# Each indirect DMA waits for the landing of an earlier one: a macaron block of routed feed-forward and attention

## The chip, the cores and the metric

The kernel runs on one core of a Trainium2 chip. The metric is the device time of one execution in microseconds. The time before is the median of three runs.

## The reference

Shapes: x is 16 batches x 512 tokens x 256 channels, float32. The block is feed-forward, attention, feed-forward, each with a residual:

```python
x = x + 0.5 * ffn(layernorm(x))
x = x + attention(layernorm(x))      # 16 heads of 16, ALiBi: first 8 heads causal, last 8 anti-causal
x = x + 0.5 * ffn(layernorm(x))

def ffn(x):                           # tokens flattened: 8192 rows of 256
    out = shared experts (2, middle 128): (silu(x wg) * (x wu)) wd
    weights, indices = top_k(softmax(x @ router_w), 2)     # of 16 routed experts, middle 64
    out += sum over the token's 2 experts of weight * (silu(x wg_e) * (x wu_e)) wd_e
```

## The kernel before

A routed expert works on its own tokens only. The kernel sorts tokens by expert through device memory: for every batch of 512 tokens POOL (GpSimd) issues eight indirect DMAs (4 tiles of 128 tokens x 2 choices) that *scatter* normalized rows of 1 KB from `xn` into `sorted_x`; the rows are then loaded in tiles of 256 by SP, run through the expert on PE, and stored into `sorted_y`; and eight indirect DMAs per batch *gather* the results from `sorted_y` into `y_tok` (or, late in the kernel, into the free halves of `q_stack` and `k_stack`), which VectorE adds to x with the token's weights (`combine`, L1637). Layer 0 is the first feed-forward and layer 1 the second. The batches of a layer are taken in groups (0 to 5 and 6 to 15 in layer 0; 0 to 6, 7 to 12 and 13 to 15 in layer 1); a group is sorted, run and gathered as a whole. So there are 2 x 16 x 8 scatters (`scatter`, L1725) and as many gathers (`fetch`, L1748), 512 in all.

Attention runs batch after batch, its 16 heads in 4 groups. PE makes the scores, ScalarE their exponentials into `p_buf` (L1336), POOL sets the masked triangles to zero (`mask`, L1782), and PE multiplies with the values (L1196). POOL also subtracts for the exact split of the shared experts' hidden values (`split`, hs_buf, L1755), takes a power for the norm (L1717), makes the third part of q and k (L1769), adds a bias (L1763) and scales the heads (L1788).

The order of all work on each engine is written out ahead of time by a planner. Each piece has a due time, a cost, the pieces that it needs and the buffers that it takes; `plan.run()` walks a model clock and gives every engine a fixed list, which it then executes in order with semaphore waits. For the planner a scatter number `n` of a batch needs scatter `n - d` "landed", a fetch likewise, where an indirect DMA occupies POOL for 1.25 and lands 2.2 later on the model clock; `d` comes from two functions:

```python
def apart_out(l, b):
    return 3 if l == 0 and b < GROUPS[0][0][1] else 2
...
def apart_back(l, b):
    return 3 if l == 1 and b >= Y_EARLY else 2
```

`GROUPS[0][0][1]` and `Y_EARLY` are both 6. The program that is built from this order does not wait for `n - d`: the first scatter of a batch waits for the positions, the others for nothing, and all eight count up one semaphore of their `xn` buffer (`sent`), all eight gathers one of their `y` buffer (`gathered`). Those who need a whole burst wait for the count of the last one: ScalarE before it writes the next batch into `xn` (L1268), SP before the first load of sorted rows of a group (L874) and before it fills the stack rows (L850), VectorE before it changes the positions (L1540), and VectorE before it combines (L1631).

Of the kernel before, what the change touches and what calls it, by code (L numbers as in the profile page):

```python
# [133 lines left out]

def y_buffer(l, b):
    return (b - Y_EARLY) % 5 if l == 1 and b >= Y_EARLY else 0

# [415 lines left out]
def build(nc, book, plan, a, out):  # L556
    ctx = ExitStack()
    with ctx:  # L558
# [144 lines left out]
        x_put = {(l, i): signal(f"x_put{l}{i}", 16) for l, n in ((0, 6), (1, 3)) for i in range(n)}  # L703
        x_got = {(l, i): signal(f"x_got{l}{i}", 16) for l in range(2) for i in range(3 if l == 0 else 2)}
        out_put = [signal(f"out_put{i}", 16) for i in range(2)]
        sent = [signal(f"sent{i}", 16) for i in range(6)]
        filled, filled_act = signal("filled", 16), signal("filled_act", 16)
        gathered = [signal(f"gathered{i}", 16) for i in range(5)]

        def all_sent(l, b):  # L710

            return sent[norm_buffer("ffn", l, b)].at(l, b, 2 * NT - 1)

        tx_in = [signal(f"tx_in{i}", 16) for i in range(7)]
        tw_in = [signal(f"tw_in{i}", 16) for i in range(9)]
        ty_put_sp, ty_put_act = ([signal(f"ty_put_{n}{i}", 16) for i in range(3)] for n in ("sp", "act"))
# [92 lines left out]
        def _(sp):  # L809
# [16 lines left out]
            def do(name, *of):  # L826
# [19 lines left out]
                elif name == "stack rows":  # L846

                    for b in EARLY:
                        sp.wait_ge(*x_put[0, b].at(b))
                        sp.wait_ge(*all_sent(0, b))  # L850
                        for d in range(ND):
                            sp.wait_ge(*xt_full.at("ffn", 0, b, d))
                    sp.dma_start(q_stack[6 * HD:ROWS_S, :, :], a["q_rows"]).then_inc(aug_in, 16)
# [8 lines left out]
                elif name == "tile x":  # L862
                    l, g, j = of
                    i = x_home(l, g, j)
                    if j == 0:
                        sp.wait_ge(*table_step.at(l, g, "row"))
                        sp.wait_ge(*filled.at(l, g, E - 2 if many_tiles(l, g) else E - 1))
                        if many_tiles(l, g):
                            sp.wait_ge(*filled_act.at(l, g, E - 1))
                        early_or_late(l, g)  # L870
                        if (l, g) == (0, 0):
                            sp.wait_ge(spare_in, 16 * len(ALL_GROUPS))
                        for b in sent_all(l, g):
                            sp.wait_ge(*all_sent(l, b))  # L874
                    if before["t_x", l, g, j]:
                        sp.wait_ge(*tx_full.at(*before["t_x", l, g, j][1:]))
                    row = sp.value_load(tile_i[l, g][j:j + 1, 1:2])
# [341 lines left out]
        def _(act):  # L1219
            def do(name, *of):  # L1220
# [37 lines left out]
                elif name == "norm":  # L1258
# [3 lines left out]
                    if before["xn", kind, l, b]:  # L1262
                        _, old_kind, old_l, old = before["xn", kind, l, b]
                        for d in range(ND):
                            act.wait_ge(*xt_full.at(old_kind, old_l, old, d))
                        if old_kind == "ffn":

                            act.wait_ge(*all_sent(old_l, old))  # L1268
                    for t in range(NT):
                        act.activation(to[:, t, :], x[:, t, :], ACT.Identity, bias=offset[kind][:, t:t + 1],  # L1270
                                       scale=rstd[kind][:, t:t + 1]).then_inc(*normal.step(kind, l, b, t))
# [107 lines left out]
        def _(dve):  # L1379
# [150 lines left out]
            def find(l, b):  # L1530

                def done(name, ins):
                    ins.then_inc(*find_step.step(l, b, name))
                    dve.wait_ge(*find_step.at(l, b, name))

                g = group_of(l, b)
                at = position[:, b].rearrange("p k t -> p (k t)")

                dve.wait_ge(*place_step.at(*newest["placed"], "position"))
                dve.wait_ge(*all_sent(l, b))  # L1540
                dve.wait_ge(*table_step.at(l, g, "row"))
                done("past", dve.scalar_tensor_tensor(
                    beyond[:, :, :], at.unsqueeze(2).broadcast_to((P, 2 * NT, E)), -float(CAP),
                    region.unsqueeze(1).broadcast_to((P, 2 * NT, E)), ALU.add, ALU.is_ge))
                done("unused", dve.tensor_tensor(
                    beyond[:, :, :], beyond[:, :, :],
                    unused[l, g][:, :].unsqueeze(1).broadcast_to((P, 2 * NT, E)), ALU.mult))
                done("rows", dve.tensor_reduce(beyond_rows[:, :], beyond[:, :, :], X, ALU.add))
                dve.tensor_tensor(at, at, beyond_rows[:, :], ALU.subtract).then_inc(*find_step.step(l, b, "at"))
# [20 lines left out]
            def do(name, *of):  # L1570
# [55 lines left out]
                elif name == "combine":  # L1626
# [1 line left out]
                    x = x_att[b % 3] if l == 0 else x_ffn[b % 2]  # L1628
                    y = tail_y[y_buffer(l, b)]
                    dve.wait_ge(*x_got[l, b % (3 - l)].at(b))  # L1630
                    dve.wait_ge(*gathered[y_buffer(l, b)].at(l, b, 2 * NT - 1))  # L1631
                    dve.wait_ge(*route_step.at(l, b, "share"))
                    for k in range(2):
                        for t in range(NT):
# [77 lines left out]
        def _(pool):  # L1712
            def do(name, *of):
# [5 lines left out]
                elif name == "scatter":  # L1719
# [2 lines left out]
                    buffer = norm_buffer("ffn", l, b)  # L1722
                    if n == 0:
                        pool.wait_ge(*place_step.at(l, b, "position"))
                    pool.indirect_dma_start(  # L1725
                        sorted_x[l, group_of(l, b)],
                        bass.IndirectOffsetOnAxis(ap=position[:, b, k, t:t + 1], axis=0),
                        xn[buffer][:, t, :], None).then_inc(*sent[buffer].step(*of))
                elif name == "fetch":
                    l, b, n = of  # L1730
                    k, t = divmod(n, NT)
                    g = group_of(l, b)
                    if n == 0:
                        pool.wait_ge(*find_step.at(l, b, "at"))
                    if n == 0 and b == GROUPS[l][g][0]:

                        for j in range(n_tiles(l, g) - 3, n_tiles(l, g)):
                            pool.wait_ge(*ty_put(l, g, j).at(l, g, j))  # L1738
                    y, landed = tail_y[y_buffer(l, b)], gathered[y_buffer(l, b)]
                    if n > 0:  # L1740
                        pass
                    elif before["y_tok", l, b]:
                        pool.wait_ge(*combined.at(*before["y_tok", l, b][1:], 2 * NT - 1))  # L1743
                    elif y_buffer(l, b) == 0:
                        pool.wait_ge(*up_full.at(0, LAST_BORROWED, NSH - 1))
                    else:
                        pool.wait_ge(*score_full.at(B - 1, NG - 1, UNITS - 1))
                    pool.indirect_dma_start(  # L1748
                        y[:, k, t, :], None, sorted_y[l, g],
                        bass.IndirectOffsetOnAxis(ap=position[:, b, k, t:t + 1], axis=0)  # L1750
                    ).then_inc(*landed.step(*of))
                elif name == "split":
                    l, b, j = of
                    pool.wait_ge(*h_hi.at(*of))
                    pool.tensor_tensor(hs_buf[j][1][:, :], h_buf[:, :], hs_buf[j][0][:, :].bitcast(F32),  # L1755
                                       ALU.subtract).then_inc(*h_lo.step(*of))
                elif name == "bias":
                    b, = of
                    if b == 0:
                        pool.wait_ge(*bias_step.at("sum"))  # L1760
                    pool.wait_ge(*normal.at("att", 0, b, NT - 1))
                    x = x_att[b % 3]
                    pool.tensor_tensor(x[:, :, :], x[:, :, :],  # L1763
                                       bias_f[:, :].unsqueeze(1).broadcast_to((P, NT, D)), ALU.add
                                       ).then_inc(*bias_added.step(b))
                elif name == "qk rest":
                    b, m, w = of
                    pool.wait_ge(*qk_second.at(*of))
                    pool.tensor_tensor(qk_part[w][:, 2, :], rest[w][:, :], qk_part[w][:, 1, :], ALU.subtract  # L1769
                                       ).then_inc(*qk_third.step(*of))  # L1770
                elif name == "mask":
                    b, g, c = of
                    ahead = forward(GH * g)
                    for u in range(*SETS[c]):
                        pool.wait_ge(*exp_done.at(b, g, u))

                    width = (S, S, S // 2)[c]
                    whole = p_buf[c][:, :, :].rearrange("p u (k x) -> p (u k) x", x=width)
                    for i, col in enumerate(((0,), (0, 3 * P), (0,))[c] if ahead else
                                            ((3 * P,), (2 * P, 3 * P), (P,))[c]):  # L1780
                        blocks = whole[:, :, col:col + P]
                        pool.affine_select(blocks, blocks, [[0, GH], [1 if ahead else -1, P]], ALU.is_ge, zero, base=0,  # L1782
                                           channel_multiplier=-1 if ahead else 1).then_inc(*masked.step(*of, i))
                elif name == "heads":
                    b, m = of
                    pool.wait_ge(*o_got[m].at(b, 1))
                    pool.wait_ge(*den_done.at(b, m, NT - 1))
                    pool.tensor_tensor(o_pack[:, m, :], o_pack[:, m, :], den[:, :], ALU.mult  # L1788
                                       ).then_inc(*o_ready.step(b, m))
# [64 lines left out]
```

## Time and profile before

| | |
|---|---|
| median of 3 runs | 2212.3 us |
| lowest and highest | 2205.24 and 2212.71 us |
| the profiled execution | 2212.71 us, span in its profile 2211.0 us |
| busy in it: PE, VectorE (DVE), ScalarE (ACT), POOL | 77%, 66%, 47%, 43% |

The span is what the profile covers; the profiled execution's time is 1.7 us longer. PE is TensorE's matmuls, PEld its weight loads, and an entry with q (SPq, POOLq) is an engine's queue: waits and DMA issues.

### The profile page before, as it was taken

To read this page: it belongs to the slowest core of one execution; us is meant where nothing else is said; L and a number is where in the kernel's file an instruction comes from. 1 tells how busy PE (TensorE), PEld (TensorE's weight loads), DVE (VectorE), ACT (ScalarE), POOL (GpSimd) and SP (SyncE) were. 2 spreads that over 40 slices of the span, in tenths; PEclk is the share of its full clock that TensorE was granted. 3 is DMA by queue.
4 is the path that set the end of the run, shared out by engine and by line. 5 is a ranking of instruction groups with operands and counts; after the bars stand their busy time and mean duration, and the time that the engine had idled before them with its cause. 6 is when DMAs were issued, how large, how long until landed. Compare 5 with 4: busy or idle time off the path is not lost. (4 is left out here: it accounts for less than half of the span.)

```text
span 2211.0 us, 35275 instructions
## 1 busy us (share of the span) xinstructions
PE 1711.7 (77%) x10696; PEld 1128.3 (51%) x10696; DVE 1469.7 (66%) x3920; ACT 1047.3 (47%) x2263; POOL 949.7 (43%) x999
## 2 busy tenths in 40 slices
PE   3758985779888888986878879888887678895382
PEld 2656664546555555654544646554554445563251
DVE  4865666878866556766678776767767868474442
ACT  3325543445555544554555555555554435563051
POOL 1643337654414131445445443433436645234704
PEclk8879996899999988988988989999998889897696
DMA  7458863645958676556439664756555796965795
GB/s 206 137 194 267 259 190 95 139 99 171 241 157 233 178 197 162 150 93 129 94 74 266 173 172 142 183 150 161 153 98 139 196 276 184 235 202 162 247 341 163
DMA packets 327978, 392.79 MB, mean 178 GB/s; under 512 B 40296, under 2 KB 269032, under 8 KB 327784
## 3 DMA queue, kind: packets, MB, share of 16 engines
q1 hardware_dynamic: 269520, 284.59, 49.3%
q0 software_dynamic: 24576, 67.14, 10.6%
q10 hardware_dynamic: 33696, 38.81, 5.3%
q8 instruction: 88, 1.44, 0.3%
q14 instruction: 98, 0.80, 0.1%
HBM read 188.58 MB, written 155.19 MB: 155 GB/s over the span
## 5 line engine op out<-in xcount | busy, mean ns | idle before, releaser
L1336 ACT ACTIVATE p_buf<-bank 128x512 f32<-128x512 f32 x640 | 363.2, 598 | 247.8 <-PE bank L1176 209.9
L1566 DVE TENSOR_REDUCE row_max<-bank 128x1 f32<-128x512 f32 (+2 forms) x768 | 349.1, 504 | 92.8 <-PE bank L1159 74.2
L1782 POOL TENSOR_SCALAR_AFFINE_SELECT p_buf<-p_buf 128x512 f32<-128x512 f32 x256 | 163.1, 651 | 375.0 <-ACT p_buf L1336 373.7
L1176 PE MATMUL bank<-q_stack,k_stack 101*128 101x512 bf16 (+3 forms) x1024 | 248.2, 322 | 70.1 <-DMA q_stack<-shift_t 47.6
L1143 PE MATMUL bank<-k_stack,q_stack 99*128 99x512 bf16 (+3 forms) x1024 | 254.7, 320 | 42.8 <-issue 26.6
L1725 POOL DMA_INDIRECT sorted_x<-xn,position x224 | 221.6, 989 | 105.2 <-issue 52.6
L1748 POOL DMA_INDIRECT y_tok<-sorted_y,position x192 | 186.1, 969 | 123.0 <-issue 44.8
L1196 PE MATMUL bank<-p_buf,v_rows 128*32 128x512 f32 (+3 forms) x2048 | 189.4, 468 | 29.0 <-POOL p_buf L1782 21.3
L1302 ACT ACTIVATE t_y<-bank 128x256 f32<-128x256 f32 x406 | 133.4, 381 | 162.2 <-PE bank L1103 130.9
L1667 DVE RECIPROCAL den<-den 128x128 f32<-128x128 f32 x128 | 110.1, 914 | 113.9 <-DMA den<-o_store 113.7
L1619 DVE SCALAR_TENSOR_TENSOR t_g<-t_th,bank 64x256 f32<-64x256 f32 x203 | 82.6, 407 | 143.7 <-ACT t_th L1293 137.4
L1092 PE MATMUL bank<-t_xt,t_w 128*128 128x256 f32 x548 | 161.4, 423 | 19.4 <-DMA t_w<-expert_w 10.2
L1176 PEld LDWEIGHTS bank<-q_stack,k_stack 101*128 101x128 bf16 x1024 | 86.3, 102 | 174.8 <-issue 63.4
L1159 PE MATMUL bank<-cbf 128*128 128x256 bf16 (+1 forms) x640 | 169.9, 266 | 0.0
L1143 PEld LDWEIGHTS bank<-k_stack,q_stack 99*128 99x128 bf16 x1024 | 94.1, 103 | 138.4 <-issue 79.3
L1287 ACT ACTIVATE t_xt<-bank 128x512 f32<-128x512 f32 x203 | 118.7, 596 | 71.4 <-PE bank L1082 36.4
L1103 PE MATMUL bank<-t_w,t_h 64*128 64x256 f32 x548 | 103.4, 456 | 47.0 <-DVE t_h L1624 42.5
L1293 ACT ACTIVATE t_th<-bank 64x256 f32<-64x256 f32 x203 | 76.3, 376 | 133.3 <-PE bank L1092 96.0
L985 PE MATMUL bank<-w_down,hs_buf 128*128 128x256 f32 x256 | 86.4, 338 | 66.2 <-POOL hs_buf L1755 65.2
L1092 PEld LDWEIGHTS bank<-t_xt,t_w 128*128 128x128 f32 x548 | 104.9, 207 | 51.5 <-issue 24.9
L1624 DVE TENSOR_TENSOR t_h<-bank,t_g 64x128 f32<-64x128 f32 x406 | 119.2, 294 | 13.2
L1755 POOL TENSOR_TENSOR hs_buf<-h_buf,hs_buf 128x512 fp32r<-128x512 f32 x64 | 81.7, 1277 | 97.7 <-ACT hs_buf L1257 94.3
(193 smaller groups left out, 3843.6 us busy)
## 6 DMA issues: line engine op xcount, KB each, us to landing
t_w<-expert_w SPq DMA_DIRECT2D x137, 256.0 KB
t_x<-sorted_x SPq DMA_DIRECT2D x137, 256.0 KB
sorted_y<-t_y SPq DMA_DIRECT2D x137, 256.0 KB
q_stack<-qk_part SPq DMA_DIRECT2D x192, 128.0 KB
k_stack<-qk_part SPq DMA_DIRECT2D x192, 128.0 KB
sorted_x<-zeros SPq DMA_DIRECT2D x69, 256.0 KB, 3.6
p_buf<-expert_w SPq DMA_DIRECT2D x66, 256.0 KB
p_buf<-sorted_x SPq DMA_DIRECT2D x66, 256.0 KB
```

What stands on the lines that cost most here:

```text
L1092: ins = pe.matmul(ps[:, 0:RT], weights[:, P * d:P * d + P], xt[:, d, :], start=(d == 0), stop=(d == ND - 1))
L1143: pe.matmul(ps[:, col:col + k1 - k0], q_stack[0:ROWS_S, h, P * qt:P * qt + P], k_stack[0:ROWS_S, h, k0:k1], start=(n == 0), stop=False, sk ...
L1159: ins = pe.matmul(dst, ident_bf, mask, start=False, stop=True, skip_group_check=True)
L1176: ins = pe.matmul(ps[:, col:col + q1 - q0], k_stack[0:ROWS_P, h, P * kt:P * kt + P], q_stack[0:ROWS_P, h, q0:q1], start=(n == 0), stop=Tru ...
L1196: ins = pe.matmul(ps[VR * hh:VR * hh + VR, q0:q1], v_rows[b % 2][:, v0:v0 + VR], p_of(u)[:, col:col + q1 - q0], start=(r == 0), stop=(r == 2),
L1302: act.activation(t_y[i][:, t, :], psum("ty", *of, t)[:, 0:D], ACT.Copy).then_inc(*ty_out.step(*of, t))
L1336: act.activation(p_of(u), psum("score", *of)[:, :], ACT.Exp).then_inc(*exp_done.step(*of))
L1566: ins = dve.tensor_reduce(row_max[g % 2][:, n:n + 1], src[:, col:col + q1 - q0], X, ALU.max)
L1624: dve.tensor_tensor(t_h[i][ME * t:ME * t + ME, :], ps[ME:P, at], t_g[:, at], ALU.mult).then_inc(*th_step.step(*of, "u", t))
L1725: pool.indirect_dma_start(sorted_x[l, group_of(l, b)], bass.IndirectOffsetOnAxis(ap=position[:, b, k, t:t + 1], axis=0), xn[buffer][:, t, ...
L1748: pool.indirect_dma_start(y[:, k, t, :], None, sorted_y[l, g], bass.IndirectOffsetOnAxis(ap=position[:, b, k, t:t + 1], axis=0)).then_inc( ...
L1782: pool.affine_select(blocks, blocks, [[0, GH], [1 if ahead else -1, P]], ALU.is_ge, zero, base=0, channel_multiplier=-1 if ahead else 1).t ...
```

## The change

The semaphores `sent` and `gathered` become three per buffer. DMA number `n` of a burst counts up number `n % d` of them, and before it is issued POOL waits until number `n - d` of the same burst has landed. Those who waited for the last of a burst now wait for its last `d`. The planner and its order stay.

```diff
-        sent = [signal(f"sent{i}", 16) for i in range(6)]
+        sent = [[signal(f"sent{i}{n}", 16) for n in range(3)] for i in range(6)]
-        gathered = [signal(f"gathered{i}", 16) for i in range(5)]
+        gathered = [[signal(f"gathered{i}{n}", 16) for n in range(3)] for i in range(5)]
 
         def all_sent(l, b):
-            return sent[norm_buffer("ffn", l, b)].at(l, b, 2 * NT - 1)
+            i, d = norm_buffer("ffn", l, b), apart_out(l, b)
+            return [sent[i][n % d].at(l, b, n) for n in range(2 * NT - d, 2 * NT)]
+
+        def all_gathered(l, b):
+            i, d = y_buffer(l, b), apart_back(l, b)
+            return [gathered[i][n % d].at(l, b, n) for n in range(2 * NT - d, 2 * NT)]
...
-                dve.wait_ge(*all_sent(l, b))
+                for landed in all_sent(l, b):
+                    dve.wait_ge(*landed)
...
-                    dve.wait_ge(*gathered[y_buffer(l, b)].at(l, b, 2 * NT - 1))
+                    for landed in all_gathered(l, b):
+                        dve.wait_ge(*landed)
...
                     if n == 0:
                         pool.wait_ge(*place_step.at(l, b, "position"))
+                    if n >= apart_out(l, b):
+                        pool.wait_ge(*sent[buffer][n % apart_out(l, b)].at(l, b, n - apart_out(l, b)))
                     pool.indirect_dma_start(
                         sorted_x[l, group_of(l, b)],
                         bass.IndirectOffsetOnAxis(ap=position[:, b, k, t:t + 1], axis=0),
-                        xn[buffer][:, t, :], None).then_inc(*sent[buffer].step(*of))
+                        xn[buffer][:, t, :], None).then_inc(*sent[buffer][n % apart_out(l, b)].step(*of))
...
-                    y, landed = tail_y[y_buffer(l, b)], gathered[y_buffer(l, b)]
+                    y, landed = tail_y[y_buffer(l, b)], gathered[y_buffer(l, b)][n % apart_back(l, b)]
+                    if n >= apart_back(l, b):
+                        pool.wait_ge(*landed.at(l, b, n - apart_back(l, b)))
```

The other three places that wait for a whole burst (SP twice, ScalarE once) loop over `all_sent` in the same way.

## Rows read from the trace of the kernel before

**Rows 1.** The page: busy time, share of the span, instructions; the software DMA queue.

```profile
PE 1711.7 (77%) x10696; PEld 1128.3 (51%) x10696; DVE 1469.7 (66%) x3920; ACT 1047.3 (47%) x2263; POOL 949.7 (43%) x999
...
q0 software_dynamic: 24576, 67.14, 10.6%
```

**Rows 2.** Busy time by stage: stretch, its length, engines, granted clock, DMA share.

```profile
330.00:2020.00 1690.00, 1388.07 (x8972) 882.87 (x8972) 1184.29 (x3019) 859.68 (x1820) 736.06 (x785) 0.90 0.65 165
...
2170.00:2211.00 41.00, 0.00 (x0) 0.00 (x0) 9.77 (x24) 0.00 (x0) 23.36 (x24) 0.52 0.44 134
```

**Rows 3.** Waits of POOL, 330 to 2020 us: total, times, longest.

```profile
POOL p_buf L1782 <- ACT p_buf L1336: 373.7, 99, 15.6
```

**Rows 4.** Waits of PE, 330 to 2020 us.

```profile
PE bank L1176 <- DMA q_stack<-shift_t: 47.6, 20, 8.4
...
PE bank L1196 <- POOL p_buf L1782: 21.3, 24, 2.3
PE bank L985 <- POOL hs_buf L1755: 17.6, 3, 14.7
```

**Rows 5.** Timeline of the end: start, length, instruction, idle before and its releaser.

```profile
2201.46 0.95 POOL L1748 DMA_INDIRECT k_stack<-sorted_y,position  x1 [0.30 <-issue]
2204.29 3.25 DVE L1637 SCALAR_TENSOR_TENSOR x_ffn<-k_stack,share,x_ffn 128x256 f32<-128x256 f32 x8 [5.35 <-issue]
```

**Rows 6.** Timeline, last scatter of batch 15 in layer 1 and who waits for it.

```profile
2078.53 0.96 POOL L1725 DMA_INDIRECT sorted_x<-xn,position  x1 [0.30 <-issue]
...
2083.70 0.29 DVE L1542 SCALAR_TENSOR_TENSOR placed<-position,c 128x128 f32<-128x128 int32 x1 [9.99 <-DMA sorted_x<-xn,position]
```

**Rows 7.** Timeline of POOL: burst A, gathers of batch 8 in layer 0.

```profile
1029.29 0.99 POOL L1748 DMA_INDIRECT y_tok<-sorted_y,position  x1 [2.65 <-DVE x_att L1637]
1030.59 0.97 POOL L1748 DMA_INDIRECT y_tok<-sorted_y,position  x1 [0.30 <-issue]
...
1032.82 1.01 POOL L1748 DMA_INDIRECT y_tok<-sorted_y,position  x1 [0.19 <-issue]
1034.14 0.95 POOL L1748 DMA_INDIRECT y_tok<-sorted_y,position  x1 [0.30 <-issue]
1035.40 0.95 POOL L1748 DMA_INDIRECT y_tok<-sorted_y,position  x1 [0.30 <-issue]
...
1040.92 0.64 POOL L1782 TENSOR_SCALAR_AFFINE_SELECT p_buf<-p_buf 128x512 f32<-128x512 f32 x1 [2.18 <-ACT p_buf L1336]
1041.72 0.97 POOL L1748 DMA_INDIRECT y_tok<-sorted_y,position  x1 [0.16 <-issue]
```

**Rows 8.** Timeline of POOL: burst B, scatters of batch 5 in layer 1.

```profile
1079.19 1.05 POOL L1725 DMA_INDIRECT sorted_x<-xn,position  x1 [0.95 <-DVE position L1494]
1080.55 0.98 POOL L1725 DMA_INDIRECT sorted_x<-xn,position  x1 [0.30 <-issue]
...
1083.60 0.99 POOL L1725 DMA_INDIRECT sorted_x<-xn,position  x1 [0.16 <-issue]
1084.89 0.97 POOL L1725 DMA_INDIRECT sorted_x<-xn,position  x1 [0.30 <-ACT p_buf L1336]
...
1086.69 0.99 POOL L1725 DMA_INDIRECT sorted_x<-xn,position  x1 [0.17 <-issue]
1087.99 0.97 POOL L1725 DMA_INDIRECT sorted_x<-xn,position  x1 [0.30 <-issue]
1089.26 0.97 POOL L1725 DMA_INDIRECT sorted_x<-xn,position  x1 [0.31 <-issue]
1090.54 0.97 POOL L1725 DMA_INDIRECT sorted_x<-xn,position  x1 [0.30 <-ACT p_buf L1336]
1091.52 1.24 POOL L1782 TENSOR_SCALAR_AFFINE_SELECT p_buf<-p_buf 128x512 f32<-128x512 f32 x2
...
1095.23 0.64 POOL L1782 TENSOR_SCALAR_AFFINE_SELECT p_buf<-p_buf 128x512 f32<-128x512 f32 x1 [2.47 <-ACT p_buf L1336]
```

**Rows 9.** Timeline of SP: its first loads of sorted rows after the last scatter.

```profile
2091.70 7.82 SPq L878 DMA_DIRECT2D p_buf<-sorted_x  x3
```

More of the change, by code:

```diff
@@ L849, in do @@
                         sp.wait_ge(*x_put[0, b].at(b))
-                        sp.wait_ge(*all_sent(0, b))
+                        for landed in all_sent(0, b):
+                            sp.wait_ge(*landed)
                         for d in range(ND):
@@ L873, in do @@
                         for b in sent_all(l, g):
-                            sp.wait_ge(*all_sent(l, b))
+                            for landed in all_sent(l, b):
+                                sp.wait_ge(*landed)
                     if before["t_x", l, g, j]:
@@ L1266, in do @@
                         if old_kind == "ffn":
-                            act.wait_ge(*all_sent(old_l, old))
+                            for landed in all_sent(old_l, old):
+                                act.wait_ge(*landed)
                     for t in range(NT):
@@ L1539, in find @@
                 dve.wait_ge(*place_step.at(*newest["placed"], "position"))
-                dve.wait_ge(*all_sent(l, b))
+                for landed in all_sent(l, b):
+                    dve.wait_ge(*landed)
                 dve.wait_ge(*table_step.at(l, g, "row"))
```

## The prediction

> **What bounds the kernel now.** I read the page's busy shares first, then the busy time by stage, then the waits of POOL and PE, and last the timeline of POOL around its indirect DMAs. TensorE is the busiest engine with 77% of the span [rows 1]; no engine is full, so the time is made of work on PE plus the holes in it. The stretch from 330 to 2020 us, the attention of 16 batches with the feed-forward work woven in, is 1690 of 2211 us. PE is busy 1388.07 us there, so its holes are 1690 - 1388.07 = 301.9 us (18%); POOL is busy 736.06 us, so it idles 953.9 us (56%) [rows 2]. Every engine runs an order fixed beforehand, so what matters about a new wait is not POOL's mean load but whether another engine is at that moment about to need what POOL does next.
>
> POOL's own idle time is ended mostly by ScalarE's exponentials: 373.7 us in 99 gaps ahead of the masks, 3.8 us a gap. That is cover for a delay that falls just ahead of such a gap [rows 3]. On the other side PE stood still for POOL's masks 24 times (21.3 us) and for POOL's half of hs_buf 3 times (17.6 us), 38.9 us together, against 47.6 us for the landing of q_stack<-shift_t [rows 4]. POOL is one of several releasers of PE and not the main one.
>
> **The change part by part.** 512 indirect DMAs are issued by POOL, 64 bursts of eight (32 bursts of scatters into sorted_x, 32 of gathers from sorted_y). Before, only the first of a burst waits for anything. After, number n of a burst waits until number n-d of the same burst has landed. d is 3 for the six scatter bursts of batches 0 to 5 in layer 0 and for the ten gather bursts of batches 6 to 15 in layer 1, and 2 for the other 48. The planner already keeps this distance in both kernels, so the order of pieces on every engine stays as it is, and no transfer, byte or instruction of arithmetic comes or goes. New are 48 x 6 = 288 guards at distance 2, 16 x 5 = 80 guards at distance 3, and one or two more satisfied waits where all of a burst is awaited.
>
> *What a guard waits for.* The trace does not give landings of these DMAs, as they share semaphores, but it shows engines that were waiting for the last one. In the quiet tail the last gather starts at 2201.46 and VectorE goes on at 2204.29: 2.83 us from start to landing, as seen by the waiter [rows 5]. Under load the last scatter of batch 15 starts at 2078.53 and the VectorE instruction that waits for it starts at 2083.70: 5.17 us [rows 6]. These are the two ends for the landing time L, and I know of nothing in the rows that makes it shorter. I take the middle, L = 4.0 us: the DMA engines are 65% busy in the long stretch [rows 2] and 44% in the tail.
>
> *What a guard finds.* Back to back, two issues start 1.27 us apart (1087.99 and 1089.26 in [rows 8]), so a predecessor two before started 2.5 us ago and one three before 3.8 us ago. At d = 3, 3.8 us covers L in the quiet tail; the 24 gathers at the very end, which lie fully on the path, therefore never stop. The other 13 bursts of d = 3 would be late by some 0.5 us each at L = 4.0, 7 us on POOL or 1 us at the end by the factor below. At d = 2, back to back, both ends of L are too long. I work the guards through two bursts of the attention stage, shifting each start by what went before.
>
> Burst A, gathers [rows 7], at L = 4.0: number 2 started at 1032.82, its predecessor at 1029.29, lands 1033.29, so it is 0.5 late; number 3 moves to 1034.64 and is just free; number 4 would start at 1035.90 and waits for 1033.29 + 4.0 = 1037.3, so the burst is now 1.9 us late. The next mask, at 1040.92, stood behind 2.18 us of idle time, and absorbs it all. Numbers 5 to 7 lie over 7.5 us behind their partners and are free.
>
> Burst B, scatters [rows 8], at L = 4.0: numbers 2 and 3 are 4.3 us and more behind their partners, free; number 4 waits 0.9 us (1083.60 + 4.0 against 1086.69), number 5 nothing more, number 6 1.4 us more, number 7 nothing more: 2.3 us late. That falls wholly on the mask at 1091.52, which had no idle time before it, and is absorbed by the 2.47 us ahead of the mask at 1095.23.
>
> So a burst costs POOL (1.9 + 2.3)/2 = 2.1 us at L = 4.0. The same walk at L = 2.83 gives 0.25 and 0.3 us, mean 0.27; at L = 5.17 it gives 4.2 and 5.6 us, mean 4.9. For 48 bursts: 13, 101 or 235 us of waiting on POOL. The middle is 101.
>
> *How much of it reaches the end.* POOL idles 56% of the time, so 0.44 of a delay meets a POOL instruction that had no gap to absorb it (in the two bursts: one of two). Of what gets through, PE takes between the share of idle time on its own side that cannot absorb more (PE is busy in 82% of the stretch, so 0.82) and what the rows on masks alone bear: PE was already waiting for 24 of 192 mask sets (16 batches, 4 groups, 3 sets), 0.13. I take 0.40, a little under their mean, as other holes follow each of these. The factor is 0.44 x 0.40 = 0.18, with ends of 0.44 x 0.13 = 0.06 and 0.44 x 0.82 = 0.36. The term is 101 x 0.18 = +18 us; its ends are 13 x 0.06 = +1 and 235 x 0.36 = +85 us.
>
> *What is queued behind a stalled guard* are POOL's masks (PE's value products wait), the second half of hs_buf (PE's down product), the power for the norm (VectorE and then ScalarE), the third part of q and k (SP's copies into the stacks, behind which SP's loads of expert tiles queue) and the head scaling. The late mask is the commonest by far, and only it and hs_buf release PE directly; SP's copies are a batch ahead in the order.
>
> *The edges.* In the tail stage the last scatter burst shares POOL with gathers at distance 3. It lands at 2083.70 [rows 6], while the first load of the sorted rows goes out at 2091.70 [rows 9]; a delay of 2 or 3 us is hidden behind the 8 us, and if that cover were gone it would be those 2 or 3 us. The price of a satisfied wait shows in no row. Each issue already has 0.30 us ahead of it, in which a wait can be taken for nothing; if it added as much again, the 15 guards of the last three gather bursts would put 4.5 us straight on the path, so 0 to 4.5 us. I take it near nothing, and put +1 us for it and the d = 3 bursts together. The extra waits of VectorE, ScalarE and SP lie in their idle time in the long stretch, and one stands ahead of the last combine.
>
> Sum: +18 + 1 = +19 us on the profiled execution's 2212.71 us, which is the slowest of the three and 0.4 us over their median of 2212.3. The forecast is 2232 us, slower by 0.9%.
>
> The Trainium skill, "DMA: Bandwidth & Descriptors", section "Anatomy of one DMA — SWDGE (gpsimd) path", fits such a transfer as about 2.0 us plus its bytes over 436e3. For 128 KB that is an estimate of 2.3 us, under the 2.5 us of two back-to-back issues, and by it no guard would ever stop POOL and the term of 18 us would be 0. The rows disagree even in the quiet tail (2.83 us), so this speaks only for the first rival.
>
> **The rivals.** *Absorbed or free.* Landings are mostly near 2.8 us and the delays fall into POOL's gaps: 13 us on POOL x 0.18 = 2 us, +1 for the waits: 2216 us, or up to 2223 where L is 4 and the factor is 0.08. For it speak burst A, whose delay vanishes wholly, and 373.7 us of gaps ahead of masks; against it the 5.17 us. The planner's order, with other pieces between the issues, also belongs here. The kernel would then be as fast as before, and the change would do nothing but make the waits exact.
>
> *Queue-bound.* L in a burst is 5.17 us or more and masks carry the delay into PE nearly every time: +85 us, 2298 us. For it speak the 65% on the DMA engines and the zero gap ahead of the mask at 1091.52; against it that a guard itself thins the queue in which the next transfer stands.
>
> *Faster: less crowding of the other queues.* The guards hold back transfers that now compete with SP's and ScalarE's. PE waits 47.6 us for q_stack<-shift_t in the long stretch [rows 4]. The software queue takes 10.6% [rows 1] of a DMA load of 65% [rows 2], 16% of the traffic on average and perhaps twice that where bursts stand. If these waits shrink by a third that is -16 us, with POOL's delays absorbed: 2197 us. It decides only if it outweighs both POOL's term and 11 us. Against it: the same bytes still move in the same stretch.
>
> **How the numbers follow.** The bound for a difference that this kernel's measurement can tell is 0.5%, 11 us. My forecast's case (2223 to 2262, slower) has 0.49; queue-bound, slower by more, 0.08; absorbed or free 0.37; faster 0.06. The range from 2206 to 2264 leaves out most of the queue-bound and the faster case. Slower by over 0.5%: 0.57; within: 0.37; faster: 0.06.
>
> **What would show it.** In the profile after: gaps ahead of POOL's indirect DMAs released by a DMA, some 100 us in all, two or three per burst of distance 2 and none in the last 24 gathers; landing times of the indirect DMAs, now countable, near 4 us; POOL's busy time unchanged; PE's waits for masks and hs_buf up by some 18 us from 38.9. The forecast fails if landings stay under 3 us, if POOL waits 100 us and PE's waits do not grow, or if landings under load are far over 5 us.

## The result, and the profile after

The changed kernel runs in 2263.5 us (median of 4 runs, 2259.7 to 2269.9) against 2212.5 us for the kernel before (four executions here): ratio 1.024, 95% interval 1.0205 to 1.0273, 2.4% or 51 us slower. The forecast was slower by 0.9%, 2232 us; its sign held and its size did not, and the measured time lies at the very top of the stated range of 2206 to 2264. The profiled execution of the changed kernel took 2255.13 us, at the low end; its span is 2253.3 us, 42 us over that of [rows 1].

The page after: busy time and the software DMA queue.

```profile
PE 1702.2 (76%) x10696; PEld 1121.1 (50%) x10696; DVE 1474.2 (65%) x3920; ACT 1046.5 (46%) x2263; POOL 947.3 (42%) x999
...
q0 software_dynamic: 24576, 67.14, 10.5%
```

The work is the same as in [rows 1], to the packet. PE's idle time went from 2211.0 - 1711.7 = 499.3 to 2253.3 - 1702.2 = 551.1 us. The busy time by stage, where 330 to 2060 us is about what [rows 2] has from 330 to 2020:

```profile
330.00:2060.00 1730.00, 1383.01 (x8985) 879.26 (x8984) 1193.98 (x3028) 858.89 (x1823) 737.88 (x789) 0.90 0.63 162
```

The waits of POOL over the whole execution (total, times, longest), answering to [rows 3]. L1737 is the issue of a scatter, L1763 that of a gather, and L1797 the mask:

```profile
POOL p_buf L1797 <- ACT p_buf L1343: 314.9, 82, 13.6
...
POOL sorted_x L1737 <- DMA sorted_x<-xn,position: 140.4, 80, 5.2
POOL y_tok L1763 <- DMA y_tok<-sorted_y,position: 117.0, 62, 5.6
...
POOL q_stack L1763 <- DMA q_stack<-sorted_y,position: 6.8, 5, 3.0
...
POOL k_stack L1763 <- DMA k_stack<-sorted_y,position: 1.8, 3, 0.6
...
POOL sorted_x L1737 <- DMA sorted_x<-k_stack,position: 0.8, 1, 0.8
```

These five are new: 266.8 us in 151 stops. A gap of 0.30 us stands ahead of any issue, so the guards hold POOL for 266.8 - 151 x 0.30 = 221 us; below this is called the *net* of the stops. The forecast had 101. The gaps ahead of the masks shrank from 373.7 to 314.9 us: that is cover used up. PE's waits, 330 to 2060 us, against [rows 4]:

```profile
PE bank L1202 <- POOL p_buf L1797: 88.0, 52, 6.7
PE bank L991 <- POOL hs_buf L1770: 59.8, 13, 15.3
PE bank L1182 <- DMA q_stack<-shift_t: 46.6, 19, 7.6
```

PE's waits for POOL's masks and hs_buf grew from 38.9 to 147.8 us, by 109, where the forecast had 18. PE's idle time in the same stretch grew by 45 us only (301.9 to 1730 - 1383.01 = 347.0): over half of the new waits took the place of others. The wait for shift_t did not change.

Burst A (gathers of batch 8 in layer 0) in the timeline of POOL, against [rows 7]:

```profile
1045.31 0.99 POOL L1763 DMA_INDIRECT y_tok<-sorted_y,position  x1 [2.26 <-DVE x_att L1646]
1046.61 0.96 POOL L1763 DMA_INDIRECT y_tok<-sorted_y,position  x1 [0.30 <-issue]
...
1052.39 1.01 POOL L1763 DMA_INDIRECT y_tok<-sorted_y,position  x1 [3.74 <-DMA y_tok<-sorted_y,position]
1055.03 0.95 POOL L1763 DMA_INDIRECT y_tok<-sorted_y,position  x1 [1.63 <-DMA y_tok<-sorted_y,position]
1061.56 0.94 POOL L1763 DMA_INDIRECT y_tok<-sorted_y,position  x1 [5.58 <-DMA y_tok<-sorted_y,position]
1062.54 2.35 POOL L1778 TENSOR_TENSOR x_att<-x_att,bias_f 128x1024 f32<-128x1024 f32 x1
1064.83 0.64 POOL L1797 TENSOR_SCALAR_AFFINE_SELECT p_buf<-p_buf 128x512 f32<-128x512 f32 x1
```

A stopped guard now measures a landing, seen as the time from the start of the awaited DMA to the start of the one that waited: number 2 started 7.1 us after number 0, number 3 8.4 us after number 1, number 4 9.2 us after number 2. The mask at 1064.83 has no gap left ahead of it (2.18 us before). Burst B, against [rows 8]:

```profile
1097.38 1.05 POOL L1737 DMA_INDIRECT sorted_x<-xn,position  x1 [0.96 <-DVE position L1501]
1098.74 0.98 POOL L1737 DMA_INDIRECT sorted_x<-xn,position  x1 [0.30 <-issue]
...
1104.15 0.99 POOL L1737 DMA_INDIRECT sorted_x<-xn,position  x1 [2.54 <-DMA sorted_x<-xn,position]
1106.35 0.97 POOL L1737 DMA_INDIRECT sorted_x<-xn,position  x1 [1.21 <-DMA sorted_x<-xn,position]
...
1109.69 0.98 POOL L1737 DMA_INDIRECT sorted_x<-xn,position  x1 [1.72 <-DMA sorted_x<-xn,position]
1110.98 0.97 POOL L1737 DMA_INDIRECT sorted_x<-xn,position  x1 [0.30 <-issue]
1115.05 0.97 POOL L1737 DMA_INDIRECT sorted_x<-xn,position  x1 [3.09 <-DMA sorted_x<-xn,position]
1117.38 0.97 POOL L1737 DMA_INDIRECT sorted_x<-xn,position  x1 [1.37 <-DMA sorted_x<-xn,position]
1118.37 1.80 POOL L1797 TENSOR_SCALAR_AFFINE_SELECT p_buf<-p_buf 128x512 f32<-128x512 f32 x3
```

The stopped numbers 2, 3, 4, 6 and 7 started 6.8, 7.6, 5.5, 5.4 and 6.4 us after their second predecessors, and the masks follow at once. Both bursts lie above the middle: over all 139 stops at distance 2 this time is 2.7 to 9.6 us, with a median of 5.3. What the engines' queues carried during burst A, in the view of the DMAs from 1044 to 1063 us:

```profile
q1 hardware_dynamic: 1670, 1.79, 64.1%
q0 software_dynamic: 192, 0.52, 18.0%
...
k_stack<-qk_part SPq DMA_DIRECT2D x6, 128.0 KB
```

SP's queue (q1) alone fills 64.1% of the 16 engines, and eight copies of q's and k's parts into the stacks, 128 KB each, are issued in this window. The trace of the kernel before had the same neighbours around its burst A, in the view of the DMAs from 1028 to 1038 us:

```profile
q1 hardware_dynamic: 1176, 1.07, 78.5%
...
k_stack<-qk_part SPq DMA_DIRECT2D x6, 128.0 KB
```

At the end of the kernel the picture is as quiet as in [rows 5], and the guards of distance 3 barely stop POOL (waits of POOL from 2200 us on). The 24 last gathers keep 0.30 us ahead of each of the others, so a guard that finds its DMA landed costs nothing that shows:

```profile
POOL k_stack L1763 <- DMA k_stack<-sorted_y,position: 1.2, 2, 0.6
```

The edge of [rows 6] and [rows 9]: the last scatter starts at 2122.47, its landing is seen at 2126.48, and SP's first load of sorted rows goes out 1.2 us later, where it was 8.0 before. The cover was nearly used up.

```profile
2122.47 0.96 POOL L1737 DMA_INDIRECT sorted_x<-xn,position  x1 [0.55 <-DMA sorted_x<-xn,position]
...
2126.48 0.29 DVE L1550 SCALAR_TENSOR_TENSOR placed<-position,c 128x128 f32<-128x128 int32 x1 [12.62 <-DMA sorted_x<-xn,position]
...
2127.63 1.87 SPq L884 DMA_DIRECT2D p_buf<-sorted_x  x3
```

### The profile page after: what moved, and what is told of

It reads as the page before. It is cut to its first block, busy times and chain, and to the rows that moved or that the text cites. A ratio compares the mean times of both kernels' runs of the same rounds, so it can differ in the third digit from the quotient of the medians.

```text
span 2253.3 us, 35352 instructions
## 1 busy us (share of the span) xinstructions
PE 1702.2 (76%) x10696; PEld 1121.1 (50%) x10696; DVE 1474.2 (65%) x3920; ACT 1046.5 (46%) x2263; POOL 947.3 (42%) x999
## 4 chain that ended last, share of the span: by engine, by line
PE 29%; DMA 26%; DVE 17%; issue 10%; POOL 10%; SPq 4%; ACT 3%; another core or an unknown queue 0%; ACTq 0%; DVEq 0%; POOLq 0%
DMA sorted_x<-xn,position 7%; DMA y_tok<-sorted_y,position 6%; DMA den<-o_store 4%; PE bank L1202 3%; PE bank L1098 3%; PE bank L991 3%; PE bank L1109 3%; PE bank L993 3%; PE bank L992 3%; PE bank L1182 2%; POOL sorted_x L1737 2%; DMA q_stack<-shift_t 2%; DVE x_att L1646 2%; PE bank L1215 2%; POOL y_tok L1763 2%
## 5 line engine op out<-in xcount | busy, mean ns | idle before, releaser
L1737 POOL DMA_INDIRECT sorted_x<-xn,position x224 | 221.4, 988 | 232.6 <-DMA sorted_x<-xn,position 140.4
L1797 POOL TENSOR_SCALAR_AFFINE_SELECT p_buf<-p_buf 128x512 f32<-128x512 f32 x256 | 161.6, 645 | 316.5 <-ACT p_buf L1343 314.9
L1182 PE MATMUL bank<-q_stack,k_stack 101*128 101x512 bf16 (+3 forms) x1024 | 244.7, 318 | 57.2 <-DMA q_stack<-shift_t 46.6
L1763 POOL DMA_INDIRECT y_tok<-sorted_y,position x192 | 185.5, 966 | 213.2 <-DMA y_tok<-sorted_y,position 117.0
L1202 PE MATMUL bank<-p_buf,v_rows 128*32 128x512 f32 (+3 forms) x2048 | 197.5, 485 | 91.0 <-POOL p_buf L1797 88.0
L1098 PE MATMUL bank<-t_xt,t_w 128*128 128x256 f32 x548 | 156.8, 413 | 21.2 <-DMA t_w<-expert_w 12.1
L1202 PEld LDWEIGHTS bank<-p_buf,v_rows 128*32 128x32 f32 x2048 | 50.0, 115 | 171.2 <-POOL p_buf L1797 112.4
L991 PEld LDWEIGHTS bank<-w_down,hs_buf 128*128 128x128 f32 x256 | 60.4, 236 | 140.5 <-issue 139.7
```

Of the source, the lines that this page charges most:

```text
L991: pe.matmul(dst, left(0), right(0), start=first, stop=False, skip_group_check=True)
L1098: ins = pe.matmul(ps[:, 0:RT], weights[:, P * d:P * d + P], xt[:, d, :], start=(d == 0), stop=(d == ND - 1))
L1182: ins = pe.matmul(ps[:, col:col + q1 - q0], k_stack[0:ROWS_P, h, P * kt:P * kt + P], q_stack[0:ROWS_P, h, q0:q1], start=(n == 0), stop=Tru ...
L1202: ins = pe.matmul(ps[VR * hh:VR * hh + VR, q0:q1], v_rows[b % 2][:, v0:v0 + VR], p_of(u)[:, col:col + q1 - q0], start=(r == 0), stop=(r == 2),
L1737: pool.indirect_dma_start(sorted_x[l, group_of(l, b)], bass.IndirectOffsetOnAxis(ap=position[:, b, k, t:t + 1], axis=0), xn[buffer][:, t, ...
L1763: pool.indirect_dma_start(y[:, k, t, :], None, sorted_y[l, g], bass.IndirectOffsetOnAxis(ap=position[:, b, k, t:t + 1], axis=0)).then_inc( ...
```

## The experiments

Ratios are to the kernel before on the same chip, with 95% intervals, and turned into microseconds by 2200. Stops are POOL's gaps ended by the landing of an indirect DMA, from the one profiled execution of each run; net is less 0.30 us each.

**Waits without guards.** The semaphores and the waits for whole bursts stay, the guards go.

```diff
-                    if n >= apart_out(l, b):
+                    if False:
...
-                    if n >= apart_back(l, b):
+                    if False:
```

> The changed kernel without its guards on POOL: three semaphores per buffer and the two or three waits for a whole burst stay. Theory (the whole loss is time in which a guard stops POOL until a landing): ratio to the kernel before 1.000 within 0.004, no gap of POOL ended by an indirect DMA, PE's waits for masks back near 21 us and for hs_buf near 65 us. Rival (the added waits and semaphores themselves cost): half of the loss or more stays, ratio 1.012 or above.

1.0021 [0.9983, 1.0058]; PE's waits for masks 23.9 us, for hs_buf 66.5 us over the run, as before (21.3 and 65.2). The loss is the guards', not the semaphores'.

**Scatters or gathers alone.** One of the two conditions set to False.

> Guards ahead of the scatters alone. In the changed kernel POOL's gaps ended by a scatter's landing are 141.2 us of 267 us, 53%. Theory (loss in proportion to the time that guards hold POOL): about half of the 2.4%, ratio 1.010 to 1.015. Rival (one kind sits on the path and the other is a batch ahead of its use, so it is free): near 1.000 or near 1.022.

> Guards ahead of the gathers alone; their gaps are 125.6 us of 267 us, 47%. Theory: ratio 1.009 to 1.014, and together with the scatters alone it adds up to 1.024. Rival (gathers are issued a batch ahead, so that only the pieces behind the scatters count): 1.003 or less, and the scatters alone 1.020 or more.

Scatters 1.0121 [1.008, 1.0162] with 116 us net of stops, gathers 1.0078 [1.0048, 1.0108] with 114. Both kinds cost; together 2.0 of the 2.4%. The gathers came out under the lower bound of their expectation (1.009), which lies within their interval.

**Distance 3 and distance 1.** The program takes its distance from functions of its own, so the planner and the order stay.

```diff
+def flight_out(l, b):
+    return 3
...
-                    if n >= apart_out(l, b):
-                        pool.wait_ge(*sent[buffer][n % apart_out(l, b)].at(l, b, n - apart_out(l, b)))
+                    if n >= flight_out(l, b):
+                        pool.wait_ge(*sent[buffer][n % flight_out(l, b)].at(l, b, n - flight_out(l, b)))
```

> All guards wait for the third before instead of the second; the order of pieces is that of both kernels. Back to back the third before started 3.8 us ago instead of 2.5. Theory (landings take 5 us and more where the loss arises, as the burst of layer 0's batch 8 shows with 8 us): a good part stays, POOL's gaps ended by landings fall from 267 to 100 to 160 us, ratio 1.008 to 1.014. Rival (landings near 4 us as predicted): nearly nothing is left, gaps under 50 us, ratio within 1.004.

> All guards wait for the issue just before; the order of pieces is that of both kernels. Theory A (a burst's loss grows with the time that guards stop POOL, and only what exceeds POOL's gaps behind the burst is passed on): with one DMA in flight each guard lasts a whole landing, POOL's gaps ended by landings come to 600 to 900 us and nearly all of what is over 100 us is passed on by a third, ratio 1.08 to 1.12. Rival B (a fifth of any delay passes on): 1.05 to 1.07.

Distance 3: 0.9965 [0.9942, 0.9988], slightly faster than before, with 99.6 us in 64 stops, 80 net. Distance 1: 1.3004 [1.2965, 1.3043], 660 us more, with 1012 us in 410 stops, 889 net. At distance 3 the stops are at the theory's lower edge and the time is the rival's; at distance 1 both are far beyond what I expected. With one indirect DMA in flight the profile can give their landing times, from start to landing, and half of them are quiet ones. The views of the scatters' line and of the gathers' line:

```profile
DMA to landing us min/median/max: 2.4/2.4/5.2
```

```profile
DMA to landing us min/median/max: 2.7/2.8/5.4
```

**Pauses instead of waits.** In the kernel before, without guards, POOL does a power over 128x4 elements (1.04 us) ahead of chosen issues, which delays it without waiting for anything.

```diff
+                    if 2 <= n <= 6 and apart_out(l, b) == 2:
+                        if paused.value:
+                            pool.wait_ge(paused.sem, paused.value)
+                        pool.tensor_tensor(pause[:, 1, :], pause[:, 0, :], minus_half[:, :], ALU.pow
+                                           ).then_inc(*paused.step(name, *of))
                     pool.indirect_dma_start(
```

> The kernel before, without guards, with a power over 128x4 elements of about 1 us put on POOL ahead of numbers 2 to 6 of each of the 48 bursts that have distance 2: 240 pauses, about 0.9 us net each, 216 us in all, against 222 us net of the guards (267 us less 151 times the 0.30 us that stand ahead of any issue). The DMAs are as dense as POOL then issues them and wait for no landing. Theory (the loss is late POOL work, whatever makes it late): ratio 1.018 to 1.028. Rival (the loss is in the DMAs themselves, in later landings of scatters and gathers for those who need them): under 1.008. Rival 2 (only the few long stops of 2 to 5 us exceed POOL's gaps, small even pauses do not): 1.005 to 1.012.

> The same pause ahead of numbers 3 and 5 only: 96 pauses, about 86 us in all, as much as the guards of distance 3 hold POOL (99.6 us in 64 gaps, 80 net), which came out at 0.9965. Theory A (delays under the size of POOL's gaps are absorbed): ratio 0.998 to 1.004. Rival (each delay costs in proportion, and the guards of distance 3 won back by thinner traffic what they cost): 1.007 to 1.011.

240 pauses: 1.0382 [1.0345, 1.0419], 84 us, above every case of the expectation; 96 pauses: 1.0076 [1.0047, 1.0106], 17 us, the rival's side. POOL's lateness alone, without any landing awaited, makes losses of this size. But at about 220 us and at 80 to 90 us alike the even pauses cost more than the guards, by some 32 and 24 us. The next two put the pauses just where the profiles show stops, by a table `STOPS[name, l, b][n]` in place of the condition.

> The kernel before without guards, with POOL pauses of 1.04 us only where the guards of distance 3 stopped POOL for over half a microsecond in their profile, and as many as fill each stop: 84 pauses ahead of 56 DMAs, about 80 us net in all. Theory (it matters where and how long POOL stops; waiting and working are alike): as with guards of distance 3, ratio 0.995 to 1.002. Rival (a guard stops POOL only as long as the traffic of that execution asks, and a written pause cannot adapt): 1.005 to 1.010, as the 96 even pauses (1.0076).

> The kernel before without guards, with pauses of 1.04 us on POOL where the guards of the changed kernel stopped it in its profile, as many as fill each stop: 227 pauses ahead of 125 DMAs, about 219 us net, against 222 us net of stops. If what counts is that POOL's later work is late, whatever makes it late, ratio 1.020 to 1.030, as the changed kernel. If waiting for a landing is cheaper than working for the same time at a fixed place, because it adapts to the traffic, 1.031 to 1.045 (240 even pauses gave 1.038).

The copy of distance 3's stops: 1.0008 [0.9969, 1.0047], as the theory has it. The copy of the changed kernel's stops: 1.0321 [1.0247, 1.0396], on the second case's side, where the kernel itself has 1.024; the intervals overlap. 84 pauses in these places cost less than 96 even ones (1.0076), so the place of the stops goes far to explain why 80 us cost next to nothing. These runs suggest that a written pause is somewhat dearer than a wait, and don't settle it.

**Lighter copies into the stacks.** From batch 1 on each copy moves 128 of its 512 columns. Three quarters of the stacks keep the rows of batch 0, so these two kernels compute another result and serve for their times only.

```diff
-                        sp.dma_start(stack[HD * blk:HD * blk + HD, HB * m:HB * m + HB, :],
-                                     qk_part[n][:, parts[blk], :])
+                        c = slice(0, S if b == 0 else P)
+                        sp.dma_start(stack[HD * blk:HD * blk + HD, HB * m:HB * m + HB, c],
+                                     qk_part[n][:, parts[blk], c])
```

> The kernel before, with a quarter of the traffic of SP's copies of q and k parts into the stacks: from batch 1 on, each of the 24 copies of a batch moves 128 of its 512 columns, so three quarters of the stacks keep batch 0's rows. These copies stand next to the longest landings. No theory on the guards is tested by this one alone; it is the base for the next. I expect 0.985 to 1.0 by shorter waits for SP's queue.

> The changed kernel with the same lightened copies (three quarters of each copy left out from batch 1 on). Theory (guards are held by landings that queue behind the copies into the stacks): POOL's gaps ended by landings fall from 267 to under 200 us and the ratio of this to the lightened kernel before is 1.010 to 1.018 instead of 1.024. Rival (landings are long for their own sake or by the other transfers): gaps above 240 us, ratio to the lightened one 1.022 to 1.028.

Without guards 0.9627 [0.9574, 0.9679], with guards 0.9781 [0.9725, 0.9836]: 0.9781 / 0.9627 = 1.016 for the guards in this setting (the medians give 2151.1 / 2112.9 = 1.018). The intervals of both are 1% wide, so this can't be told from 1.024; what differs clearly is the stops. The stops of POOL in the lightened kernel with guards:

```profile
POOL sorted_x L1738 <- DMA sorted_x<-xn,position: 93.0, 63, 5.1
POOL y_tok L1764 <- DMA y_tok<-sorted_y,position: 77.4, 51, 5.1
...
POOL q_stack L1764 <- DMA q_stack<-sorted_y,position: 7.5, 7, 1.9
POOL k_stack L1764 <- DMA k_stack<-sorted_y,position: 1.6, 3, 0.7
```

179.5 us in 124 stops against 266.8 in 151, so with three quarters of the copies' bytes gone 87 us of stops went. That is a third of them, between two profiled executions, and the lightened kernel also runs 3.7% faster for itself. What makes the other two thirds is not separated: other transfers, what is left of the copies, and the landing that a quiet DMA needs.

**Early, middle, late.** A condition `guarded(name, l, b)` beside the distance: before the first attention, in the middle, and from the last scatters of layer 1 (batch 12) on.

> Guards only for the scatter bursts of layer 0 before batch 14 and the gather bursts of layer 0 before batch 3, the ones ahead of the first attention. In the changed kernel these stop POOL for 53 us, and the stretch up to the first store of an attention result grew from 438 to 452 us. Theory (each stretch pays its own part, and the profiles show it): ratio 1.004 to 1.008. Rival (the loss goes by the time POOL is stopped, 53 of 267 us): 1.005 too, so this run tells only with the next.

> Guards only for the bursts in the middle: scatters of layer 0 from batch 14, of layer 1 up to batch 11, gathers of layer 0 from batch 3 to 14. They stop POOL for 152 us, 57% of the whole, but that stretch grew by 8 us only (1263 to 1271). Theory (in the attention stretch PE has other holes that the late masks merely take the place of): ratio 1.002 to 1.007. Rival (loss in proportion to POOL's stops): 1.014, over 1.011.

> Guards only for the late bursts: scatters of layer 1 from batch 12, all gathers of layer 1 and the last of layer 0. They stop POOL for 61 us, 23%, and the stretch grew by 21 us (510 to 531). Theory: ratio 1.008 to 1.012, more than the middle with two and a half times as much stopping. Rival: 1.005 to 1.006.

```
guards   ratio   interval          net stops   loss / stops
early    1.0047  1.0021 to 1.0073   43 us      10 / 43  = 0.24
middle   1.0113  1.0079 to 1.0147  127 us      25 / 127 = 0.20
late     1.0079  1.0042 to 1.0115   57 us      17 / 57  = 0.30
```

The three add up to 2.39%, the whole. With their intervals the rates reach from 0.11 to 0.37, 0.14 to 0.26 and 0.16 to 0.44, so they can't be told apart. The middle cost several times what the stretches of two profiles had suggested (1263 and 1271 us): two single executions from different runs are no measure of a stage to some microseconds. My theory that the middle is nearly free fell, and the proportional rival held there; the late part (1.0079) lies between the two and decides nothing.

**A new order.** The planner is told 5.0 in place of 2.2 for scatter and fetch, and so puts more other pieces between the issues.

```diff
-            part(at[3] + 0.01 * n, "POOL", 1.25, ("scatter", l, b, n), (position, "DVE"), *some, lag=2.2)
+            part(at[3] + 0.01 * n, "POOL", 1.25, ("scatter", l, b, n), (position, "DVE"), *some, lag=5.0)
```

> The changed kernel, guards as they are, with the planner told that a scatter or gather lands 5.0 instead of 2.2 after POOL is done with it, so that it puts other pieces between the issues of a burst. Theory (the guards cost because they stop POOL with work waiting behind them): POOL's gaps ended by landings fall from 267 us to under 120, ratio 0.995 to 1.008. Rival (the new order delays the scatters and gathers themselves, which SP's loads and VectorE's combine need): gaps fall but the ratio stays above 1.015.

> The order planned for a landing after 5.0, without guards. It was 1.1% faster than the kernel before with guards. Theory A (the order alone gains, the guards still cost what they stop POOL for, 161 us in the replanned kernel's profile against 267): 0.978 to 0.986. Rival B (the order gains nothing by itself and the guards' thinner traffic gains): 0.992 to 1.0.

> The order planned for a landing after 5.0, with all guards at distance 3. At distance 2 it ran at 0.989 and without guards at 1.002. Theory (a little pacing helps the other queues, and distance 3 stops POOL less): 0.985 to 0.992. Rival (the gain grows with how much the guards thin the traffic): between the two, 0.993 to 0.999.

> The order planned for a landing after 5.0, without guards, with such pauses where the guards stopped POOL in the replanned kernel's profile. That order ran at 1.002 without guards and at 0.989 with them. If the gain is in the spacing of the DMAs in time, which the pauses copy, 0.988 to 0.996. If the gain needs the wait for the landing itself, 0.999 to 1.010.

```
new order with                      ratio   interval          net stops
guards as in the changed kernel     0.9891  0.9852 to 0.9929  132 us
guards of distance 3                0.9936  0.9912 to 0.996    42 us
no guards                           1.002   0.9993 to 1.0047    0
pauses where the guards stopped     0.9943  0.9907 to 0.9978  (135 us of pauses)
```

With the guards of the change the new order beats both kernels: 1.1% faster than before and 3.4% faster than the changed one (0.9891 / 1.024 = 0.966). It was not the expected way: the stops fell to 161 us in 96 and not under 120, distance 3 lies in the rival's range, and the order gains nothing alone. With 132 us of stops it is faster than with none, and 140 pauses, work that computes nothing, make it 0.8% faster. So holding POOL back at these issues gains, whether by a wait or by idle work. The DMAs are further apart by it, and all of POOL's later work moves too; which of these gains is not separated. PE's waits in the new order, first without and then with guards:

```profile
PE bank L1182 <- DMA q_stack<-shift_t: 62.9, 25, 7.5
```

```profile
PE bank L1182 <- DMA q_stack<-shift_t: 53.7, 25, 6.8
```

It is 55.1 us with guards of distance 3 and 53.2 with the pauses, so all three are 8 to 10 us lower; that is a part of the 28 us at most, and in the old order the same wait hardly moved. TensorE's clock is no rival here: its mean granted clock over all executions has a median of 0.892 without guards and 0.894 with them.

## Why the prediction was wrong

*The sign and the place* were right: the loss is made by the 288 guards at distance 2, by POOL standing still, with masks and hs_buf late behind it.

*The landing time L = 4.0 us* is the step that failed. I took the middle of two landings, 2.83 us from the tail and 5.17 us from late in the run [rows 5, rows 6], and neither stood in a burst of the long stretch. In burst A guards waited for landings of 7.1, 8.4 and 9.2 us, in burst B of 5.4 to 7.6 us, and the median of all stops at distance 2 is 5.3. There the q and k copies of SP stand in the same 16 engines, and with lighter copies a third of the stops went. The stage's mean DMA load of 65% hid that the bursts meet these copies; the view of the kernel before from 1028 to 1038 us, with SP's queue at 78.5%, had it. So A lost 3.74 + 1.63 + 5.58 less what stood there before, 10.2 us and not 1.9, and B 8.7 us and not 2.3.

*The term.* 101 us of stops were forecast, with ends 13 and 235; 221 us net were measured, near the upper end. Twelve of the stops, 9.2 us net, are at distance 3; the others make 4.4 us a burst against 2.1. By the forecast's own walk (2.1 us at L = 4.0, 4.9 at 5.17) one landing time of about 5.0 us would have given that, an estimate. With the factor of 0.18 it would have been 40 us, and 2253 us.

*The factor 0.18* came out at 51 / 221 = 0.23, 0.20 to 0.30 by stage. As a rough mean it held for the changed kernel, and the rest of the miss, 11 us, is this. It isn't a property of the kernel: 80 us of stops at distance 3 gave -8 us, 889 us at distance 1 gave 660 (0.74). My terms for it missed in part, too: in the long stretch PE's waits for masks and hs_buf grew by 109 us, where 18 were forecast, and PE's idle time by 45, so over half of what reached PE replaced other waits.

*A term that the forecast left out* is PE's own speed. TensorE's mean granted clock had a median of 0.890 over the executions of the kernel before on the chip of the first four experiments, 0.888 there without guards, 0.882 with those of the scatters or of the gathers alone, and 0.878 over the five executions of the changed kernel, on its own chip. PE was busy 1702.4 us at 0.886 (no guards) and 1719.4 us at 0.876 (gathers alone) with the same 10696 matmuls; over the 17 profiles with full copies and without distance 1 it is some 13 us for 0.010 of clock. So about a quarter of the 51 us may be PE running slower and not standing still; that is an estimate, and it sets different chips side by side. In the two profiles of the pages it doesn't show, as they were taken at 0.882 before and 0.887 after. That the clock is lower in the slower kernels is seen; why it is, no run shows.

*Guards of distance 3, the tail, the satisfied waits* were right in size: 9.2 us net in twelve stops (7 forecast), 1.2 us in two gaps ended by landings in the last 24 gathers (none forecast), and 1.002 for all waits without guards. The 8 us of cover at the edge shrank to 1.2 us.

*The rivals.* Queue-bound had the right mechanism and stops (235 us), with a factor of 0.36 that was too high. Absorbed or free was wrong for distance 2; at distance 3 the time was as it says, with 80 us of stops and not 13. The faster rival named a force that the new order bears out: holding DMAs back can give back something. It was not by shift_t in the changed kernel, whose wait stayed at 46.6 us.

The fit of the Trainium skill, "DMA: Bandwidth & Descriptors", section "Anatomy of one DMA — SWDGE (gpsimd) path", gives an estimate of 2.3 us for 128 KB; the quiet scatters at distance 1 land in 2.4 us and the gathers in 2.7. The trace agrees where it is quiet; at the stops of the changed kernel it was 5.3 us in the median and up to 9.6, and there the measurement decides. The section "Queues, rings and completion order" of the same page of the Trainium skill says that a DMA engine takes turns between queues packet by packet. The 87 us of stops that went with the copies' bytes go with that; no run here tests the turns themselves. The section "Why a DMA increments its semaphore by 16 and not by 1" of that page of the Trainium skill asks for one semaphore for each DMA in flight, because shared counts can be reached by a later one's parts. The change does that, and the semaphores themselves cost nothing here (1.002).

## What to carry to other kernels

A wait for a landing is priced by the landing in the traffic where it stands, not by a quiet one or a mean load: look up which transfers share the DMA engines in just that stretch, and take the longest as the upper end. Before taking a distance of 2, try 3: here one more DMA in flight turned 2.4% into nothing, with waits as exact and the same order. If an order is planned ahead, try the planner with the landing time that the chip shows (5.0 in place of 2.2 is the one value tried here); guards and plan together were worth 1.1% where either alone was worth nothing or a loss.

## What the runs showed of the hardware

An indirect DMA of 128 KB landed 2.4 us (scatter) or 2.7 us (gather) after its start in the quiet case of distance 1. With SP's queue at 64.1% of the 16 engines one that waited for it started 9.2 us after it, and 9.6 us is the longest in the changed kernel. In a kernel of fixed order, work on GpSimd that computes nothing and only holds back what follows made the whole faster: 1.002 to 0.994 with 140 pauses of 1.04 us. And the same 10696 matmuls kept PE busy for 1702.4 us at a mean granted clock of 0.886 and for 1719.4 us at 0.876.
